# B's rows spread over the partitions through memory, the third decay in PSUM, and the products with B behind the three scans

## The edit

B's 16 rows of a chunk go to memory beside C's and come back by broadcast transfers of two rows (512 KB) each into two SBUF buffers. The three bf16 parts, their subtractions and TensorE's broadcasts are gone. The bank that they held takes the decays of group 2, so each decay buffer is single. The product for the next step stands behind the third scan and behind the small work of the step, and GpSimd's multiplication for a step waits for that product instead of for the third scan. The order of transfers in the queue is rewritten for this. The diff is cut to its core; the lines left out drop what has no user any more and change the count of weight loads from 11 to 10.

```diff
@@ -121,6 +121,7 @@
             return ctx.enter_context(nc.semaphore(name))
+        b_scratch = nc.dram_tensor("b_scratch", (HALVES, N, CH), F32, kind="Internal").ap()
         ids_sb = sb("ids_sb", [P, GT], I32)
@@ -290,10 +291,8 @@
             bc_rows = sb("bc_rows", [32 + N, CH], F32, mctx)
             b_rows, c_rows = bc_rows[0:N, :], bc_rows[32:32 + N, :]
-            b_part = sb("b_part", [N, CH], BF16, mctx)
             sp_ln = sb("sp_ln", [P, MT, CH], F32, mctx)
-            b_parts = sb("b_parts", [96, 2, CH], BF16, mctx)
-            sel = sb("sel", [96, N, P], BF16, mctx)
+            b_bc = sb("b_bc", [P, 2, CG, CH], F32, mctx)
             a_neg = sb("a_neg", [P, MT, N], F32, mctx)
             a_exp = sb("a_exp", [P, MT, N], F32, mctx)
@@ -305,17 +304,8 @@
             h_last = sb("h_last", [P, MT, N], F32, mctx)
-            b_bc = ps("b_bc", [P, CH], mctx)
-            decay_ps = ps("decay_ps", [P, 2, CH], mctx)
-            decay_sb = sb("decay_sb", [P, 2, CH], F32, mctx)
-            def decay(c, n, m):
-                if c == NCH - 1 and n == N - 1 and m == MT - 1:
-                    return b_bc[:, :]
-                return decay_ps[:, m, :] if m < 2 else decay_sb[:, n % 2, :]
+            decay_ps = ps("decay_ps", [P, MT, CH], mctx)
             y_ps = ps("y_ps", [P, MT, CH], mctx)
@@ -457,30 +442,34 @@
                 sp.dma_start(dst, src).then_inc(weights_in, 16)
-            def spread_c(c, first=False, tiles=False):
-                s = c % 2
+            def store_rows(c):
                 k, uses = pre_use(c, "XP")
                 sp.wait_ge(freed[k], uses + 2)
-                sp.dma_start(c_scratch[s], c_rows[:, :]).then_inc(c_stored, 16)
-                sp.wait_ge(c_stored, 16 * c + 16)
+                sp.dma_start(b_scratch[c % 2], b_rows[:, :]).then_inc(c_stored, 16)
+                sp.dma_start(c_scratch[c % 2], c_rows[:, :]).then_inc(c_stored, 16)
+                sp.wait_ge(c_stored, 32 * c + 32)
                 settle(sp, passed)
-                for g in range(N // CG):
-                    if not (first and g < 2):
-                        sp.wait_ge(hc_ready, c * N + (g - 1) * CG + 2)
-                        settle(sp, passed)
-                    src = c_scratch[s:s + 1, g * CG:(g + 1) * CG, :].broadcast_to([P, CG, CH])
-                    sp.dma_start(c_bc[:, g % 2, :, :], src).then_inc(c_loaded[g % 2], 16)
-                    if tiles and g > 3:
-                        if g == 4:
-                            sp.wait_ge(table_ready, 1)
-                            sp.wait_ge(hc_added, c * N + 1 + HS)
-                            for k in range(2):
-                                sp.wait_ge(scattered[k], 16 * 2 * TPC * (FIRST_CHUNKS // 2))
-                            settle(sp, passed)
-                        load_rows(g - 4)
-                        load_weights(g - 4)
+            def spread(scratch, dst, loaded, group):
+                c, g = group // GROUPS, group % GROUPS
+                src = scratch[c % 2:c % 2 + 1, g * CG:(g + 1) * CG, :].broadcast_to([P, CG, CH])
+                sp.dma_start(dst[:, g % 2, :, :], src).then_inc(loaded[g % 2], 16)
+            def spread_b(group):
+                if group > 1:
+                    sp.wait_ge(dbu_ready, (group - 1) * CG + 1)
+                    settle(sp, passed)
+                spread(b_scratch, b_bc, b_loaded, group)
+            def spread_c(group):
+                if group > 1:
+                    sp.wait_ge(hc_ready, (group - 1) * CG + 2)
+                    settle(sp, passed)
+                spread(c_scratch, c_bc, c_loaded, group)
             def store_residual(c):
@@ -512,16 +501,35 @@
                     .then_inc(w2_in[i], 16)
-            spread_c(0, first=True)
-            for c in range(1, NCH - 1):
-                spread_c(c)
-                store_residual(c - 1)
-            sp.wait_ge(pad_ready, 1)
-            sp.dma_start(lists[PAD_ROW:PAD_ROW + TS, :].rearrange("(i p) d -> p i d", p=P), pad[:, :, :])\
-                .then_inc(padded, 16)
-            spread_c(NCH - 1, tiles=True)
+            store_rows(0)
+            spread_b(0)
+            spread_c(0)
+            for group in range(1, NCH * GROUPS):
+                c, g = group // GROUPS, group % GROUPS
+                if g == 0:
+                    store_rows(c)
+                spread_b(group)
+                if group > 1:
+                    spread_c(group - 1)
+                if g == 1 and c > 1:
+                    store_residual(c - 2)
+                if c == NCH - 1 and g > 4:
+                    if g == 5:
+                        sp.wait_ge(table_ready, 1)
+                        sp.wait_ge(hc_added, c * N + 1 + HS)
+                        for k in range(2):
+                            sp.wait_ge(scattered[k], 16 * 2 * TPC * (FIRST_CHUNKS // 2))
+                        settle(sp, passed)
+                    load_rows(g - 5)
+                    load_weights(g - 5)
+                if group == GROUPS * (NCH - 2):
+                    sp.wait_ge(pad_ready, 1)
+                    sp.dma_start(lists[PAD_ROW:PAD_ROW + TS, :].rearrange("(i p) d -> p i d", p=P), pad[:, :, :])\
+                        .then_inc(padded, 16)
+            spread_c(NCH * GROUPS - 1)
+            load_rows(3)
+            load_weights(3)
             store_residual(NCH - 2)
             for j in range(4, NT):
                 if j == 5:
@@ -626,7 +627,7 @@
                                 .then_inc(last_hc[0], 1)
                         break
-                    pool.wait_ge(scanned, MT * (q + 2))
+                    pool.wait_ge(dbu_ready, q + 3)
                     pool.wait_ge(hc_added, q + 1)
                     nc.gpsimd.tensor_tensor(hc[:, n % HS, :, :], hst[:, n % 2, :, :],
@@ -758,22 +757,10 @@
                 act.wait_ge(filled[k], uses + 1)
                 nc.scalar.activation(dt_sb[:, :], work[k][DT0:DT0 + R, :], ACT.Copy).then_inc(dt_ready, 1)
-                nc.scalar.activation(b_parts[0:N, c % 2, :], work[k][B0:B0 + N, :], ACT.Copy)
-                nc.scalar.activation(b_rows[:, :], work[k][B0:B0 + N, :], ACT.Copy).then_inc(rows_ready, 1)
                 if c > 0:
-                    act.wait_ge(c_stored, 16 * c)
-                evacuate(c, "XP", c_rows[:, :], C0, C0 + N)
-            def middle_part(c):
-                act.wait_ge(part_taken, c + 1)
-                nc.scalar.activation(b_part[:, :], b_rows[:, :], ACT.Copy).then_inc(part_cast, 1)
-                nc.scalar.activation(b_parts[32:32 + N, c % 2, :], b_rows[:, :], ACT.Copy).then_inc(part_cast, 1)
-            def last_part(c):
-                act.wait_ge(middle_taken, c + 1)
-                nc.scalar.activation(b_parts[64:64 + N, c % 2, :], b_rows[:, :], ACT.Copy).then_inc(parts_ready, 1)
+                    act.wait_ge(c_stored, 32 * c)
+                evacuate(c, "XP", bc_rows[:, :], B0, C0 + N)
             def first_z_of(m):
@@ -916,12 +903,8 @@
                         i = (c * N + n) * MT + m
-                        kept = i + 1 if m < 2 else i + 1 - MT
-                        if not more and n == N - 1 and m == MT - 1:
-                            act.wait_ge(dbu_ready, NCH * N + 1)
-                        elif kept > 0:
-                            act.wait_ge(scanned, kept)
-                        nc.scalar.activation(decay(c, n, m), delta[:, s, m, :], ACT.Exp,
+                        act.wait_ge(scanned, i + 1)
+                        nc.scalar.activation(decay_ps[:, m, :], delta[:, s, m, :], ACT.Exp,
                                              scale=a_neg[:, m, n:n + 1]).then_inc(decay_ready, 1)
                     if not begun and n == 0:
@@ -1087,11 +1065,11 @@
                 for _ in range(times):
-                    nc.tensor.matmul(b_bc[:, :], rows, rows[:, 0:1].broadcast_to([P, CH]), start=True, stop=True)
+                    nc.tensor.matmul(decay_ps[:, MT - 1, :], rows, rows[:, 0:1].broadcast_to([P, CH]), start=True, stop=True)
             pe.wait_ge(ones_ready, 1)
             spin(16, ones[:, :])
-            pe.wait_ge(weights_in, 16 * 11)
+            pe.wait_ge(weights_in, 16 * 10)
             def claim(use):
@@ -1199,17 +1177,6 @@
                 mm.then_inc(filled[k], 1)
-            def broadcast_b(c, n):
-                if n >= N:
-                    c, n = c + 1, n - N
-                if n == 0:
-                    pe.wait_ge(parts_ready, c + 1)
-                pe.wait_ge(dbu_ready, c * N + n + 1)
-                nc.tensor.matmul(b_bc[:, :], sel[:, n, :], b_parts[:, c % 2, :], start=True, stop=True)\
-                    .then_inc(b_bc_ready, 1)
             def skip(c):
@@ -1241,8 +1208,6 @@
                 begun, more, most = c > 0, c + 1 < NCH, c + 2 < NCH
                 for n in range(N):
-                    if n + AHEAD < N or more:
-                        broadcast_b(c, n + AHEAD)
                     if n == 0 and begun:
                         skip(c)
```

(44 more changed lines are left out.)

## The program it belongs to

```python
h = embed(x)                                   # (4, 1024, 192)
xin, res = split(layernorm(h) @ in_proj_w.T)   # D_INNER = 384 each
xin = silu(causal_conv(xin))
dt, Bm, Cm = split(xin @ x_proj_w.T)           # 48, N_STATE = 16, 16 columns
delta = softplus(dt @ dt_proj_w.T + bias)
for t in time:                                 # per channel d and state n
    h[d, n] = exp(delta[t, d] * A[d, n]) * h[d, n] + delta[t, d] * Bm[t, n] * u[t, d]
    y[t, d] = sum_n h[d, n] * Cm[t, n]
h = h + ((y + u * D) * silu(res)) @ out_proj_w.T
h = h + moe(layernorm(h))                      # router, top 2 of 8, silu experts
```

## Baseline

| | |
|---|---|
| median of 3 runs | 1177.68 us (1173.99 to 1178.55) |
| profiled execution, its own time | 1181.03 us |
| its span in the profile | 1179.3 us |
| granted TensorE clock, mean over the span | 0.944 |
| busy: TensorE, VectorE, ScalarE, GpSimd | 93%, 69%, 60%, 58% |
| of 80 us in the scan stage (420 to 500 us) busy: TensorE, VectorE, ScalarE, GpSimd | 78.34, 77.14, 58.15, 57.83 us |
| the same for 860 to 1179 us (expert stage), of 319 us | 303.87, 51.90, 127.08, 116.58 us |

### Profiler output for the unedited kernel

One profiled execution on the slowest core, in us unless ns is written; L12 is line 12 of the kernel. 1 busy time (PEld: TensorE's weight loads), 2 busy tenths in 40 slices (PEclk: granted clock), 3 DMA queues, 4 the chain that ended last, 5 costly groups with the idle time before them and its releaser, 6 DMA issues. The chain is left out here.

```text
span 1179.3 us, 14394 instructions
## 1 busy us (share of the span) xinstructions
PE 1090.8 (93%) x4514; PEld 641.6 (54%) x4514; DVE 818.7 (69%) x1148; ACT 706.3 (60%) x1361; POOL 684.6 (58%) x336
## 2 busy tenths in 40 slices
PE   9998899899889899989989987787999999999995
PEld 3333344435435344444543533333788988999885
DVE  5499899899999989989999998999341111111111
ACT  2766668758967966875875793454543444444440
POOL 6666566566686677667658667666433333333333
PEclk9999899899989989989989997888999999999998
DMA  2111411321241141142133115155178877888772
GB/s 70 50 39 36 108 36 53 83 64 54 68 111 43 54 116 67 38 96 89 37 80 98 61 37 131 58 143 153 52 177 189 205 193 189 191 199 205 187 175 24
DMA packets 92684, 119.65 MB, mean 101 GB/s; under 512 B 9970, under 2 KB 81090, under 8 KB 92608
## 3 DMA queue, kind: packets, MB, share of 16 engines
q1 hardware_dynamic: 75616, 94.16, 28.3%
q0 software_dynamic: 16992, 24.58, 11.0%
HBM read 92.87 MB, written 17.95 MB: 94 GB/s over the span
## 5 line engine op out<-in xcount | busy, mean ns | idle before, releaser
L631 POOL TENSOR_TENSOR hc<-hst,c_bc 128x1536 f32<-128x1536 f32 x126 | 434.4, 3447 | 232.4 <-DVE hst L1621 232.4
L1226 PE MATMUL y_ps<-hc,ident 128*128 128x512 f32 x756 | 376.2, 636 | 0.0
L1226 PEld LDWEIGHTS y_ps<-hc,ident 128*128 128x128 f32 x756 | 147.0, 202 | 175.6 <-issue 174.3
L663 POOL DMA_INDIRECT out<-ys,token x72 | 111.8, 1553 | 197.0 <-issue 105.7
L1636 DVE TENSOR_TENSOR dbu<-du,b_bc 128x1536 f32<-128x1536 f32 x128 | 221.1, 1728 | 2.3 <-PE b_bc L1210 2.2
L924 ACT ACTIVATE decay_ps<-delta,a_neg 128x512 f32<-128x512 f32 x256 | 169.5, 683 | 81.0 <-DVE hst L1621 80.1
L1047 ACT ACTIVATE xp<-tr,affine 64x256 f32<-64x256 f32 (+3 forms) x160 | 77.5, 536 | 138.3 <-PE tr L1336 137.7
L1621 DVE TENSOR_TENSOR_SCAN hst<-decay_ps,h_last,dbu 128x512 f32<-128x512 f32 x128 | 155.9, 1259 | 4.1 <-ACT decay_ps L924 4.1
L1621 DVE TENSOR_TENSOR_SCAN hst<-decay_ps,dbu 128x512 f32<-128x512 f32 x128 | 148.3, 1200 | 11.7 <-ACT decay_ps L924 11.5
L1358 PE MATMUL hp<-xp,w_sb 64*128 64x256 f32 (+1 forms) x1440 | 154.6, 367 | 0.0
L1358 PEld LDWEIGHTS hp<-xp,w_sb 64*128 64x128 f32 x1440 | 127.9, 190 | 20.2 <-issue 8.0
(11 more groups left out here) (243 smaller groups left out, 1343.8 us busy)
## 6 DMA issues: line engine op xcount, KB each, us to landing
c_bc<-c_scratch SPq DMA_DIRECT2D x64, 512.0 KB, 3.7
w_sb<-w SPq DMA_DIRECT2D x40, 576.0 KB, 5.3
w_sb<-w SPq DMA_DIRECT2D x40, 288.0 KB, 4.1
w_sb<-w SPq DMA_DIRECT2D x40, 192.0 KB, 4.0
xt<-lists SPq DMA_DIRECT2D x32, 197.0 KB, 4.5
du<-sp_one POOLq DMA_DIRECT2D x7, 768.0 KB, 8.2
delta<-du POOLq DMA_DIRECT2D x7, 768.0 KB, 5.7
w_sb<-w SPq DMA_DIRECT2D x40, 96.0 KB, 4.0
```

The lines of the kernel that those rows point to most:

```text
L631: nc.gpsimd.tensor_tensor(hc[:, n % HS, :, :], hst[:, n % 2, :, :], c_bc[:, (n // CG) % 2, n % CG:n % CG + 1, :].broadcast_to([P, MT, CH]) ...
L663: nc.gpsimd.indirect_dma_start(out, bass.IndirectOffsetOnAxis(token[:, j % 4, t:t + 1], 0), ys[:, j % 4, t, :], None, bounds_check=TOK - 1 ...
L1226: mm = nc.tensor.matmul(y_ps[:, m, :], ident[:, :], hc[:, n % HS, m, :], start=False, stop=(n == N - 1))
```

## Timing with the edit

Faster: a run takes 1.1% less time than it did.

| | before | after |
|---|---|---|
| median | 1177.37 us (4 runs) | 1164.05 us (4 runs, 1162.55 to 1166.1) |
| ratio, 95% interval | | 0.989 (0.9873 to 0.9908) |
| span of the profiled execution | 1179.3 us | 1161.0 us |
| first product with B | 57.03 us | 55.70 us |
| first matmul of the expert stage | 837.62 us | 825.97 us |

The kernel became 13.3 us faster. The forecast was 1191 us, slower. Of the 18.3 us between the two spans, 11.7 us lie ahead of the expert stage; that stage itself took 341.7 us in the one profile and 335.0 us in the other. In the profiles of the six experiments, where its code is the same, it took 337 to 342 us, so the rest is not put down to the change. The 11.7 us come out of the scan stage and its head: the last scan ended at 829.9 us before (not at about 820 us) and ends at 818.2 us after.

The account below looks back on a forecast made before the run. The scan stage, about 57 to 820 us, was taken as bound by VectorE, busy 75 of every 80 us. Terms 15 + 2 - 5 - 10 + 15 - 3 = +14 us gave 1191 us, between 1174 and 1209.

Parts of the forecast that it names:

- The price of the order: Scan stage, VectorE: first scan right behind the product it reads, 0.12 us a step, about 15 us in 127 steps.
- as allowed: Scan stage: 2 us more for a product reading SBUF instead of PSUM and a third scan reading PSUM instead of SBUF.
- the term of 15 us for the transfers of delta: GpSimd multiplies later, so the next chunk's delta transfers come about 2 us later in each of seven chunks: 15 us.
- the relief: Scan stage: 10 us off for TensorE's broadcasts and their wait, 5 us for VectorE's subtractions, 3 us for ScalarE's conversions.
- a way to the other side: Scan stage: VectorE's waits vanish, delta transfers keep enough slack, the semaphore gap is hidden, leaving 1166 us.

## Looking back

### Why the prediction was wrong

It forecast 1191 us, between 1174 and 1209, 14 us slower; the kernel took 1164.05 us, 13.3 us less than the 1177.37 us of before. The main cause of the gain: B no longer goes through TensorE in three parts. With both TensorE's broadcasts and the split of B into parts left out of the kernel before (so that every product reads one and the same row), and nothing else changed, it took 1150.87 us, 27.9 us less; without the broadcasts alone the gain was 12.2 us, without the split alone 8.5 us. The changed kernel gives 12 to 15 us of that back, above all for the new order of products and scans.

**The price of the order was right.** The prediction took 0.12 us a step, 15 us in all, because a scan right behind the product it reads cannot overlap it. The trace shows 5.14 us a step instead of 5.01 us, 16.5 us in 127 steps. The changed kernel comes to the expert stage 12.3 us later than the old kernel without broadcasts and split: it pays the 16.5 us and has 6.1 us less of router waits. The product with both operands in SBUF takes 1.741 instead of 1.728 us, under 2 us in 128, as allowed, and the scans did not get longer with the third decay in PSUM (1.21 to 1.27 us on average, where the third took 1.21 to 1.28 us before).

**The first step that failed: the term of 15 us for the transfers of delta.** The prediction let GpSimd start 1.8 us later behind the third scan, and so both accumulating transfers of the next delta come 2 us later in each of seven chunks. VectorE's wait for them grew from 4.8 to 6.2 us, 1.4 us and not 15. The later start was taken for a later arrival as VectorE sees it. What counts is the distance between GpSimd's multiplication of step 12, behind which the second transfer is issued, and the point where VectorE asks for the result. In the fifth chunk this was 518.83 to 528.90 us, 10.07 us, before, and 505.83 to 515.67 us, 9.84 us, after; in six of the seven chunks it was 10.1 to 10.8 us before and 9.8 to 10.5 us after. VectorE's reading point moves with the product that releases GpSimd, for both stand in VectorE's queue with nearly the same work between them: two products and five scans before, one product and six scans after, beside the small work. Nor did the first transfer matter: it took 6.2 us to land instead of 8.2 us, and in both kernels it had landed in that chunk before the second was issued. Only in the first chunk did the distance shrink by about 2 us (10.46 to 8.52 us, VectorE's wait from 2.44 to 2.90 us), and that was not the order's doing: the old order without broadcasts and split had 8.79 us there, and 7.7 us of waits for delta in all, more than the 6.2 us of the changed kernel.

**The second: the relief was taken too small.** The prediction had 10 us for TensorE's broadcasts and their waits, 3 us for ScalarE and 5 us for VectorE's subtractions, 18 us. The rows of the changed kernel show 11.7 us of router waits gone (12.3 to 0.6), 9.9 us of waits for decays (15.6 to 5.7), 2.2 us of waits for the broadcast itself, 4.7 us of subtractions (seven of 0.67 us) and 1.3 us at the first product: 29.8 us. The missing part is above all the waits for decays, of which the prediction took only 3 us, as ScalarE's own work (it counted four instructions a chunk; ScalarE runs 1321 instead of 1361, which is five). They are TensorE's too. With the broadcasts alone left out and all of ScalarE's conversions kept they fell to 5.0 us and the kernel took 1164.77 us; with the split alone left out they stayed at 14.9 us and it took 1168.47 us. ScalarE works its queue in order, and where it stands before a projection that TensorE has not delivered, the decays behind it are late: its waits for the rows of xin fell from 18.1 to 4.8 us with the change and those for the norm's rows (xn_a) from 22.2 to 10.0 us, without the broadcasts alone to 11.3 and 14.5 us, while without the split alone they stayed at 18.4 and 21.2 us.

With these terms the sum comes close: 16.5 us for the order, 1.7 us for the product, 1.4 us for delta, less 29.8 us, is 10.2 us less; the expert stage began 11.7 us earlier. Left out of this sum is a small product at the end of the last chunk, which took 3.82 instead of 2.25 us.

The prediction named a way to the other side, 1166 us: no waits of VectorE left, enough slack for the delta transfers and the gap of the order hidden. The number is close to the 1164.05 us, but in part by luck. The gap is not hidden (0.13 us a step), and the waits for decays and delta are still 5.7 and 6.2 us; the slack did hold.

**A wait at the head of TensorE's queue costs even without the matmul.** The changed kernel with TensorE waiting at the head of each step for the product two steps ahead, and with no matmul added, took 1214.57 us, 50 us more, and VectorE's waits for router products came back at 24.3 us. This wait is released later in the new order than it was in the old, and TensorE's clock was lower with it (0.90 on average between 100 and 820 us instead of 0.93), so 50 us is no measure of the old cost. What share of the 12.2 us that the kernel before gains without broadcasts is wait, and what share the 50.7 us of matmuls, was not separated. More time at the high clock it was not: the mean granted clock between 100 and 820 us was 0.93 in the kernel before, without the broadcasts, without both and after the change. The slow stretches can still have fallen on work that VectorE waited for: in the fifth chunk the clock was low before the change during the router products, and after it only during the accumulation behind them.

**What the prediction did not see at all: why the product stands where it does.** The old order with B in SBUF, the product ahead of the third scan and GpSimd released by that scan, took 1285.18 us, 121 us more than the changed kernel. Each product lasted 2.835 us on average instead of 1.741 us, because it has two SBUF operands and waits until GpSimd's multiplication is over. The Trainium skill, in "SBUF — State Buffer", section "Who interferes with whom", says that a VectorE instruction with two SBUF inputs contends with a GpSimd instruction that reads SBUF. The same section of the Trainium skill calls the ports that they share an exclusive lock and says that the order of issue decides which of the two is blocked. The traces agree: begun at 390.62 us beside a multiplication that had begun at 388.43 us and ended at 391.87 us, the product ended at 393.49 us. In the changed kernel GpSimd's 3.44 us lie in the 3.45 us of the three scans, which read one operand from SBUF and one from PSUM (1.205 and 1.267 us on average without and with h_last, 1.200 and 1.259 us before, so undisturbed). GpSimd's release by the product sees to that, and the third decay in PSUM keeps the third scan at one SBUF operand too. A scan with two SBUF operands does wait: in the kernel before with only the product moved behind the scans, one third scan with its decay in SBUF began at 140.16 us, beside a multiplication that ended at 142.66 us, and took 3.59 us instead of 1.20 us. The new order with the third decay left in SBUF and GpSimd released by the product was not run, so what that move is worth is not measured. The order's 0.13 us a step are the price of having B in SBUF; with the old order, B in SBUF costs 121 us more than with the new.

### What to carry to other kernels

A small instruction at the head of an in-order queue costs what everything behind it waits for: look at the idle time ahead of it and ask who needs the next instructions. When a start moves later, measure the slack from the event that moved to the event that consumes it, both before and after, since on one queue they often move together. And before an operand goes from PSUM to SBUF, look at what GpSimd reads at that moment: place VectorE's instructions with two SBUF operands where GpSimd is still.

### What the runs showed of the hardware

- VectorE with two SBUF operands and GpSimd's multiplication held each other up at every size seen here, from 128x32 to 128x1536. With B in PSUM the 128x1536 product took 1.728 us on average, though it ran beside GpSimd in nearly every step of the kernel before. In that kernel, with only the product moved behind the scans (1283.96 us, 107 us slower), two products of 128x32 that took 0.29 us took 3.50 us beside GpSimd, and the product du<-delta,u_sb took 4.36 us on average instead of 1.76 us. One such place, at the end of the last chunk, was there before the change (2.25 us) and is there after it:

```profile
806.91 3.82 DVE L1532 TENSOR_TENSOR placed<-pick,place 128x64 f32<-128x64 f32 x1
```

  The same product takes 0.22 or 0.23 us the seven other times.
- Two VectorE instructions that do not depend on each other overlap by about 0.08 us; where the second reads the first there are 0.04 us between them. That is 0.12 us for a dependence inside one engine.
- TensorE's clock fell to its lower level just after 2.36 us of idling, inside a stage in which it was otherwise busy 91% of the time, and stood there for some 10 us. With neither broadcasts nor split it fell too, behind 1.99 us of waiting for ScalarE, and the router products of the same chunk took 0.59 us a pair. In the changed kernel, which idled twice for about 1 us at this place (0.99 and 0.98 us), they took 0.39 us, and the clock fell behind them, for some 3 us.
- Twice the broadcast traffic (33.5 MB more, 41% instead of 26% of the transfer engines' time between 57 and 820 us) cost almost nothing: C's transfers took 5.3 instead of 3.7 us to land, and GpSimd waited for one of them once, for 2.0 us.
